# Fill products where TensorE waits, banks claimed first, and a new order of all engines, in a fused two-layer attention and feed-forward kernel

## The chip, the cores and the metric

The kernel runs on one core of a Trainium2 chip. Its time is the device time of one execution in microseconds (us); a profiled execution also gives the span, which is the time from the first to the last instruction on the core.

## The reference

Four blocks, each added to `x` (4 batches of 512 rows of 128 values, fp32). The context has 4 batches of 77 rows of 128.

```python
x = x + xattn0(layernorm(x), ctx)   # 16 heads of 8, causal mask, softmax, output projection
x = x + ffn0(layernorm(x))          # relu(x @ W1q + b1) @ W2q + b2, W1q and W2q in {-1, 0, 1}, width 512
x = x + xattn1(layernorm(x), ctx)   # one head of 128, softmax
x = x + ffn1(layernorm(x))          # (silu(x @ gate) * (x @ up)) @ down, integer weights / 127, width 384
```

## The kernel before

All data stays in the core's on-chip memory. Each batch of 512 rows is a tile of 128 partitions x 4 x 128. Nothing is scheduled at run time: every engine has one program, written out by hand as a list of steps, and semaphores tie the lists together. An engine executes its list in order, so a step that waits holds up all that stands behind it.

TensorE's list is the table in `tensor_steps`. An entry names a step, and the last number or two are the batch and the part of it. In words:

- `xT` (`turn_x`, L375): transposes the normalised rows of block `l`, batch `b` (the normalisation, "LN", is VectorE statistics, GpSimd's inverse root, and ScalarE's `x_hat` for three tiles of four).
- `q` (`project_q`, L381): the queries of block 0 for batches 1 to 3. ScalarE splits off a high part (`q_hi`, L698), VectorE the low rest (`q_lo`, L1034), and SyncE copies both into `q_stack` with 8 + 4 DMAs per batch (L351, L355). Batch 0 (`q0`) goes without DMAs.
- `s` (`scores`, L455, a mask product at L458): scores of 128 rows x 4 heads. VectorE takes their maxima (`maxima`, L1120). After 16 of them, `max_parts` and `m` (`turn_max`, L491) turn the maxima, and ScalarE and VectorE put them into `q_stack` (`take_max`, L704, L707, L1141).
- `p` (`scores_t`, L481, mask at L483): the same scores transposed, with the maxima subtracted, 10 chunks a batch. ScalarE takes `exp` (L758). `at` (L507) multiplies with the values, ScalarE copies (`copy_rows`, L716), `ab` (L517) turns back, VectorE divides (`normalise`, L1150, L1154), `oT` (L526) turns again, ScalarE copies (`copy_oT`, L722).
- `y` (`output`, L536): the last product of each of the four blocks; VectorE adds it to `x` (`residual`, L1175).
- `h` (`hidden0`, L548, L549): hidden layer of the first feed-forward block. `sim`, `pT` (L585, L594): scores and turned probabilities of block 2, with `exp1` (L780) and `copy_pT` (L803) on ScalarE. `gu` (`gate_up`, L605, L606): gate and up products of the last block, with `silu` (L795) on ScalarE and `gated` on VectorE. The silu function needs a table load (L786).

The eight banks of PSUM, into which TensorE writes, form three rings: `turn` with 2 banks, `score` and `exp` with 3 each. A step claims the next bank of its ring with `claim`: it waits until whoever read that bank last has freed it. In most steps other waits, for data, come ahead of or behind the claim. In batch 0 the score steps with group g >= 2 issue one extra product `ident16 x masks16` (128 x 320, bf16, L454) into the claimed bank; the score product overwrites it.

Of the kernel before, what the change touches and what calls it, by code (L numbers as in the profile page):

```python
# [44 lines left out]
GK = HG * KP  # L45
# [69 lines left out]
def tensor_steps():  # L115

    return [
# [30 lines left out]
    ]  # L148

# [40 lines left out]
def build(nc, x, first, early, masks, late, rows, ints, selector, out):  # L190
# [10 lines left out]
    with ExitStack() as ctx:  # L201
# [164 lines left out]
        def _(pe):  # L366
            def turn_x(l, b):
# [3 lines left out]
                ring_.claim(pe, key)  # L371
                pe.wait_ge(ln_xh, norm_at[l, b] + 1)
# [5 lines left out]
            def project_q(b):  # L378
                ER.claim(pe, ("q", b))
                ER.wait_taken(pe, ("xT", 0, b))  # L380
# [80 lines left out]
            def scores_t(b, c):  # L461

                key = ("p", b, c)
                if b == 0 and c == 0:
                    pe.wait_ge(sel_in, 16)
# [1016 lines left out]
```

## Time and profile before

| | |
|---|---|
| median of 2 timed runs | 169.33 us (167.63 and 171.03) |
| profiled execution | 166.55 us, of which the span is 164.7 us |
| TensorE (PE) busy | 150.4 us, 91% of the span |
| VectorE (DVE), ScalarE (ACT), GpSimd (POOL) busy | 109.2, 89.1 and 58.7 us |
| mean granted TensorE clock | 0.989 of full speed |

The profiled execution is 2.78 us below the median of the timed runs and 1.08 us below the faster of them. A row of a timeline gives the start of a group, its busy time, the engine, the line, and in brackets the idle time ahead of it with what ended it. The busy time of a product includes its way through the array, so the rate of TensorE is read from the distance between starts.

### The profile page before, as it was taken

The numbers are of one execution on the slowest core, as the hardware profiler recorded it, in microseconds if no ns is written. First come the engines' busy times: TensorE is split into PE (matmuls) and PEld (weight loads), VectorE is DVE, ScalarE is ACT, GpSimd is POOL, SyncE is SP. The second block draws the span as 40 slices with busy tenths as digits, with TensorE's granted clock in tenths as the row PEclk, the third lists the DMA queues.
The fourth block names the chain that finished last, engine by engine and source line by source line (L and its number), as shares of the span: only waits on it lengthen the run. The fifth ranks groups of instructions, "written<-read, shape, count | busy, mean of one in ns | idle before, by whom it ended". The sixth has DMA issues, their size and how long they took to land.

```text
span 164.7 us, 2857 instructions
## 1 busy us (share of the span) xinstructions
PE 150.4 (91%) x974; PEld 108.9 (66%) x974; DVE 109.2 (66%) x329; ACT 89.1 (54%) x194; POOL 58.7 (36%) x111
## 2 busy tenths in 40 slices
PE   7888989799999999998999989999999698999991
PEld 7634448456656635545454689798898476899891
DVE  1368969696586859585596685934595753973821
ACT  3376165584464437466682571674629858836400
POOL 3780174798000001700005925625067355050000
PEclk9999999999999999999999999999999978999999
DMA  5999243524000430000000000000000000002203
GB/s 147 348 371 224 41 108 70 159 66 105 22 4 10 103 80 4 0 0 0 0 6 0 0 0 4 0 0 4 0 0 0 0 4 0 4 0 64 68 21 106
DMA packets 6974, 8.82 MB, mean 54 GB/s; under 512 B 816, under 2 KB 5040, under 8 KB 6832
## 3 DMA queue, kind: packets, MB, share of 16 engines
q1 hardware_dynamic: 6816, 7.73, 17.2%
q0 software_dynamic: 144, 0.92, 2.4%
q8 instruction: 8, 0.13, 0.3%
q14 instruction: 6, 0.05, 0.1%
HBM read 5.23 MB, written 1.05 MB: 38 GB/s over the span
## 4 chain that ended last, share of the span: by engine, by line
PE 71%; DVE 8%; ACT 7%; DMA 5%; SPq 4%; issue 3%; DVEq 0%
PE turn L536 19%; PE turn L507 8%; PE score L455 5%; PE exp L481 5%; DMA early_sb<-in_early 3%; SPq L351 3%; PE score L585 3%; DVE max L1120 2%; DMA q_stack<-lo 2%; PE turn L517 2%; PE exp L605 2%; PE exp L606 2%; PE turn L375 2%; PE score L605 2%; PE score L606 2%
## 5 line engine op out<-in xcount | busy, mean ns | idle before, releaser
L949 POOL TENSOR_SCALAR var_eps<-mean_var 128x4 f32<-128x4 f32 x16 | 3.7, 232 | 84.3 <-DVE mean_var L1029 84.1
L1120 DVE TENSOR_REDUCE max<-score 128x4 f32<-128x308 f32 x64 | 27.2, 470 | 8.6 <-PE score L455 4.5
L758 ACT ACTIVATE probs<-exp 128x512 f32<-128x512 f32 x40 | 22.3, 597 | 8.6 <-PE exp L483 8.4
L682 ACT ACTIVATE x_hat<-x_sb,minus_mean_rstd,rstd 128x128 f32<-128x128 f32 x48 | 20.1, 484 | 10.4 <-POOL minus_mean_rstd L954 10.4
L455 PE MATMUL score<-k_stack,q_stack 96*128 96x320 f32 x64 | 23.0, 406 | 2.0 <-DMA q_stack<-lo 1.2
L481 PE MATMUL exp<-q_stack,k_stack 128*128 128x512 f32 x48 | 18.8, 451 | 0.5 <-DVE lo L1034 0.2
L1025 DVE BATCH_NORM_STATS2 bn_stats<-x_sb 128x6 f32<-128x128 f32 x64 | 13.8, 278 | 6.3 <-DMA x_sb<-in_x 6.2
L455 PEld LDWEIGHTS score<-k_stack,q_stack 96*128 96x128 f32 x64 | 11.8, 193 | 8.2 <-issue 3.8
L952 POOL TENSOR_TENSOR rstd<-var_eps,minus_half 128x4 f32<-128x4 f32 x16 | 16.6, 1037 | 0.0
L507 PE MATMUL turn<-probs,v_block 128*32 128x512 f32 x128 | 15.8, 600 | 0.1
L536 PE MATMUL turn<-w_ternary,probs 128*128 128x128 f32 x128 | 15.2, 277 | 0.0
L536 PEld LDWEIGHTS turn<-w_ternary,probs 128*128 128x128 f32 x128 | 14.6, 192 | 0.4 <-issue 0.4
L958 POOL TENSOR_SCALAR x_hat<-x_sb,mean_var,rstd 128x128 f32<-128x128 f32 x16 | 12.8, 802 | 0.0
L536 PE MATMUL turn<-down_w,probs 128*128 128x128 f32 x96 | 11.2, 275 | 0.0
L536 PEld LDWEIGHTS turn<-down_w,probs 128*128 128x128 f32 x96 | 11.0, 192 | 0.1
L1175 DVE TENSOR_TENSOR x_sb<-turn,x_bias 128x512 f32<-128x512 f32 x8 | 5.5, 688 | 8.1 <-PE turn L536 8.1
L481 PEld LDWEIGHTS exp<-q_stack,k_stack 128*128 128x128 f32 x48 | 8.8, 194 | 2.8 <-issue 1.9
L970 POOL TENSOR_TENSOR x_bias<-x_sb,rows_sb 128x512 f32<-128x512 f32 x8 | 10.1, 1284 | 0.1
L795 ACT ACTIVATE probs<-exp 128x512 f32<-128x512 f32 x12 | 6.9, 589 | 6.0 <-PE exp L606 6.0
L1039 DVE TENSOR_TENSOR lo<-turn,hi 128x512 fp32r<-128x512 f32 x8 | 5.5, 687 | 6.2 <-ACT hi L688 6.2
L716 ACT ACTIVATE attn_rows<-turn 128x512 f32<-128x512 f32 x8 | 4.8, 596 | 8.7 <-PE turn L507 8.7
L483 PEld LDWEIGHTS exp<-masks_sb 128*128 128x128 bf16 x40 | 3.8, 96 | 7.3 <-issue 5.8
(132 smaller groups left out, 301.6 us busy)
## 6 DMA issues: line engine op xcount, KB each, us to landing
q_stack<-hi SPq DMA_DIRECT2D x24, 64.0 KB, 2.0
late_sb<-in_late SPq DMA_DIRECT2D x1, 1395.5 KB, 9.3
x_sb<-in_x SPq DMA_DIRECT2D x4, 256.0 KB, 5.4
out<-x_sb SPq DMA_DIRECT2D x4, 256.0 KB, 2.3
k_stack<-in_selector POOLq DMA_DIRECT2D x1, 896.0 KB, 10.3
q_stack<-lo SPq DMA_DIRECT2D x12, 64.0 KB, 2.1
ints_sb<-in_ints SPq DMA_DIRECT2D x1, 576.0 KB, 4.3
early_sb<-in_early SPq DMA_DIRECT2D x1, 460.5 KB, 4.8
```

The source lines that it names most:

```text
L455: last = nc.tensor.matmul(o, qst[0:96, b % QSLOTS, g, t * P:(t + 1) * P], kst[0:96, b, g, 0:GK], start=True, stop=t > 0)
L481: nc.tensor.matmul(o, ks[:, col:col + P], qst[:, b % QSLOTS, 2 * u + g], start=n == 0, stop=n == len(parts) - 1)
L507: last = nc.tensor.matmul(T.bank(key)[PW * j:PW * j + PW, :], vx[:, b, n, u, j], pr[:, b % 2, HALF * u + j + n], start=n == 0, stop=n == 1)
L536: last = nc.tensor.matmul(T.bank(key)[:, t * P:(t + 1) * P], lhs(f, t), rhs[f], start=f == 0, stop=f == n - 1)
L682: last = nc.scalar.activation(xh[:, b, t], xs[:, b, t], ACT.Identity, bias=shift[:, b, t:t + 1], scale=rstd[:, b, t:t + 1])
L758: nc.scalar.activation(pr[:, b % 2, c], ER.bank(key)[:], ACT.Exp, scale=HD ** -0.5).then_inc(ER.freed_sem(key), 1)
L795: nc.scalar.activation(sg[:, n % 3], ER.bank(key)[:], ACT.Silu, scale=QSCALE).then_inc(ER.freed_sem(key), 1)
L952: nc.gpsimd.tensor_tensor(rstd[:, b], ve[:, b], half[:], ALU.pow).then_inc(ln_rstd, 1)
L958: last = nc.gpsimd.tensor_scalar(xh[:, b, t], xs[:, b, t], mv[:, b, t, 0:1], rstd[:, b, t:t + 1], ALU.subtract, ALU.mult)
L970: nc.gpsimd.tensor_tensor(xb[:, b], xs[:, b], bias.unsqueeze(1).broadcast_to([P, TILES, D]), ALU.add).then_inc(bias_done, 1)
L1025: last = nc.vector.bn_stats(stats[:, b, t], xs[:, b, t])
L1120: nc.vector.tensor_reduce(mx[:, b, t, HG * g:HG * g + HG], s_[:, :, 0:KV], AX.X, ALU.max).then_inc(SR.freed_sem(key), 1)
```

## The change

The table `STREAM` gives for 15 steps a number of fill products, 33 in all: the product `ident16 x masks16` into the bank that the step has just claimed. Nobody reads the result, since the step's own first product overwrites it. The eight at the old place (L454) are gone, so there are 25 more than before. For this every step now claims its bank first, issues its fill products, and then waits for its data; before, many steps waited for data first. The lists of TensorE, ScalarE and VectorE are reordered in many places, most of them by one or two positions. GpSimd's and SyncE's lists stay as they are.

```diff
+STREAM = {("s", 0, 1, 0): 1, ("s", 0, 0, 1): 2, ("s", 0, 3, 1): 1, ("s", 0, 1, 2): 1, ("s", 0, 3, 2): 6,
+            ("s", 0, 0, 3): 2, ("s", 0, 2, 3): 2, ("m", 0): 1, ("s", 1, 1, 3): 3, ("xT", 2, 0): 1,
+            ("xT", 2, 1): 3, ("y", 2, 1): 1, ("y", 2, 2): 6, ("xT", 2, 3): 2, ("gu", 0, 2): 1}
+            def stream(bank, step):
+                for _ in range(STREAM.get(step, 0)):
+                    nc.tensor.matmul(bank[:, 0:GK], ident16, masks16, start=True, stop=True)
...
             def scores(b, t, g):
                 key = ("s", b, t, g)
+                SR.claim(pe, key)
+                stream(SR.bank(key), key)
...
-                SR.claim(pe, key)
                 o = SR.bank(key)[:, 0:GK]
-                if b == 0 and g >= 2:
-                    nc.tensor.matmul(o, ident16, masks16, start=True, stop=True)
...
+            def claim_output(l, b):
+                key = ("y", l, b)
+                T.claim(pe, key)
+                stream(T.bank(key), key)
...
                 elif st[:2] == ("y", 2):
+                    claim_output(2, b)
                     ER.wait_taken(pe, ("pT", b))
```

Two lines of the table of TensorE's steps, before and after, from where batch 0 hands over to batch 1: the first transposed scores `("p", 0, 0)` now stand ahead of `("s", 1, 0, 0)`.

```diff
-        ("s", 0, 2, 3), ("s", 0, 3, 3), ("xT", 0, 2), ("v0", 0), ("m", 0), ("v0", 1), ("s", 1, 0, 0), ("p", 0, 0),
+        ("s", 0, 2, 3), ("s", 0, 3, 3), ("xT", 0, 2), ("v0", 0), ("m", 0), ("v0", 1), ("p", 0, 0), ("s", 1, 0, 0),
```

Near the end, `("pT", 3)` now stands ahead of `("gu", 0, 2)`:

```diff
-        ("sim", 3), ("gu", 0, 0), ("gu", 0, 1), ("xT", 3, 1), ("gu", 0, 2), ("pT", 3), ("y", 2, 3), ("gu", 1, 0),
+        ("gu", 0, 1), ("xT", 3, 1), ("pT", 3), ("gu", 0, 2), ("y", 2, 3), ("gu", 1, 0), ("gu", 1, 1), ("gu", 1, 2),
```

In VectorE's list, among others, `q_lo(1)` and `ln_begin(1, 1)` move back, and `residual(0, 0)` moves ahead of the last maxima of batch 2:

```diff
             queries0_lo(3)
+            maxima(0, 0, 2)
             ln_begin(0, 2)
+            keys_lo(1)
             q_lo(1)
-            maxima(0, 0, 2)
             maxima(0, 1, 2)
-            keys_lo(1)
...
+            residual(0, 0)
             maxima(2, 3, 3)
             max_parts(2)
-            residual(0, 0)
             take_max(2)
...
             x_lo(1, 0)
-            ln_begin(1, 1)
             residual(0, 2)
             copy_keys1(("kq",), kq)
+            ln_begin(1, 1)
             ln_begin(1, 2)
-            relu(0, (1,))
             normalise(3, 0)
             normalise(3, 1)
+            relu(0, (1,))
             relu(0, (3,))
```

On TensorE, where the first queries by DMA are made. L381 is the query product of batch 1, L454 the old extra product. Before:

```order
L455 MATMUL score<-k_stack,q_stack 128x320 x3
L454 MATMUL score<-masks_sb 128x320
L455 MATMUL score<-k_stack,q_stack 128x320
L458 MATMUL score<-masks_sb 128x320
L381 MATMUL exp<-x_hatT,early_sb 128x512
L454 MATMUL score<-masks_sb 128x320
L455 MATMUL score<-k_stack,q_stack 128x320
```

After, with the lines moved by the added code (L466 is the score product, L469 the mask, L375 a fill product, L393 the query product):

```order
L466 MATMUL score<-k_stack,q_stack 128x320 x2
L375 MATMUL score<-masks_sb 128x320
L466 MATMUL score<-k_stack,q_stack 128x320
L393 MATMUL exp<-x_hatT,early_sb 128x512
L466 MATMUL score<-k_stack,q_stack 128x320
L469 MATMUL score<-masks_sb 128x320
L375 MATMUL score<-masks_sb 128x320
L466 MATMUL score<-k_stack,q_stack 128x320
```

The query product stands ahead of the scores with group 2 now, and a fill product stands ahead of the last score in front of it.

On TensorE between the first block's last attention products and its end (hidden layer of the first feed-forward block, `ab`, `bq`, `oT`). Before, from the last of `at`:

```order
L507 MATMUL turn<-probs,v_block 32x512 x8
L548 MATMUL exp<-hi,w_ternary 128x512
L549 MATMUL exp<-lo,w_ternary 128x512
L548 MATMUL score<-hi,w_ternary 128x512
L549 MATMUL score<-lo,w_ternary 128x512
L548 MATMUL exp<-hi,w_ternary 128x512
L549 MATMUL exp<-lo,w_ternary 128x512
L548 MATMUL score<-hi,w_ternary 128x512
L549 MATMUL score<-lo,w_ternary 128x512
L517 MATMUL turn<-first_sb,attn_rows 128x128 x8
L562 MATMUL score<-k1T,bq_columns 128x308
L526 MATMUL turn<-first_sb,attn 128x128 x4
```

After (L569 and L570 are the hidden layer, L531 the `ab`, L583 the `bq`, L541 the `oT`):

```order
L520 MATMUL turn<-probs,v_block 32x512 x8
L569 MATMUL exp<-hi,w_ternary 128x512
L570 MATMUL exp<-lo,w_ternary 128x512
L569 MATMUL score<-hi,w_ternary 128x512
L570 MATMUL score<-lo,w_ternary 128x512
L531 MATMUL turn<-first_sb,attn_rows 128x128 x8
L569 MATMUL exp<-hi,w_ternary 128x512
L570 MATMUL exp<-lo,w_ternary 128x512
L569 MATMUL score<-hi,w_ternary 128x512
L570 MATMUL score<-lo,w_ternary 128x512
L583 MATMUL score<-k1T,bq_columns 128x308
L541 MATMUL turn<-first_sb,attn 128x128 x4
```

The two `ab` stand behind the second hidden part and no longer behind the fourth; two hidden parts now lie between `ab` and the `oT` that needs their result.

On TensorE from the third turned probabilities to the last block's first products. Before:

```order
L594 MATMUL exp<-first_sb,probs 77x128 x4
L536 MATMUL turn<-v,probs 128x128 x4
L375 MATMUL exp<-first_sb,x_hat 128x128 x4
L581 MATMUL score<-bq_k,one_32nd 128x320
L585 MATMUL score<-wq_k,x_hatT 128x77 x4
```

After (L617 is `pT`, L556 the output product, L603 and L607 `sim`, L631 and L632 `gate_up`, L386 the transpose):

```order
L617 MATMUL exp<-first_sb,probs 77x128 x4
L375 MATMUL turn<-masks_sb 128x320 x6
L556 MATMUL turn<-v,probs 128x128 x4
L375 MATMUL exp<-masks_sb 128x320 x2
L386 MATMUL exp<-first_sb,x_hat 128x128 x4
L603 MATMUL score<-bq_k,one_32nd 128x320
L607 MATMUL score<-wq_k,x_hatT 128x77 x4
```

Six fill products stand ahead of the output product of batch 2, and two ahead of the transpose behind it.

## Rows read from the trace of the kernel before

**Rows 1.** The page: span, busy time of the engines, granted clock in 40 slices.

```profile
span 164.7 us, 2857 instructions
...
PE 150.4 (91%) x974; PEld 108.9 (66%) x974; DVE 109.2 (66%) x329; ACT 89.1 (54%) x194; POOL 58.7 (36%) x111
...
PEclk9999999999999999999999999999999978999999
```

**Rows 2.** One stretch of a table by stretches: busy us by engine, granted clock.

```profile
133.80:137.20 3.40, 3.40 (x12) 2.82 (x12) 1.97 (x11) 2.85 (x12) 1.05 (x4) 0.50 0.01 2
```

**Rows 3.** Timeline of TensorE, 15 to 31 us.

```profile
15.88 1.18 PE L455 MATMUL score<-k_stack,q_stack 96*128 96x320 f32 x3 [0.52 <-DVE max L1120]
...
17.55 1.02 PE L381 MATMUL exp<-x_hatT,early_sb 128*128 128x512 f32 x2
...
22.48 0.30 PE L454 MATMUL score<-masks_sb 128*128 128x320 bf16 x1
...
22.77 0.31 PE L454 MATMUL score<-masks_sb 128*128 128x320 bf16 x1
...
29.91 0.41 PE L455 MATMUL score<-k_stack,q_stack 96*128 96x320 f32 x1 [1.16 <-DMA q_stack<-lo]
...
30.20 0.51 PE L481 MATMUL exp<-q_stack,k_stack 128*128 128x512 f32 x1
```

**Rows 4.** Timelines of ScalarE, VectorE and the DMA queue, and the chain, 18 to 30 us.

```profile
18.61 0.69 ACT L698 ACTIVATE hi<-exp,early_sb 128x512 fp32r<-128x512 f32 x1 [2.92 <-PE exp L381]
...
19.88 0.75 DVE L1034 SCALAR_TENSOR_TENSOR lo<-exp,early_sb,hi 128x512 fp32r<-128x512 f32 x1
...
21.43 0.63 DVE L1048 TENSOR_TENSOR probs<-exp,probs 32x462 fp32r<-32x462 f32 x1
...
24.36 3.85 SPq L355 DMA_DIRECT2D q_stack<-lo  x4
...
26.27 3.60 DMA q_stack<-lo
```

**Rows 5.** Timeline of all engines, 33 to 36 us.

```profile
33.45 1.38 PE L455 MATMUL score<-k_stack,q_stack 96*128 96x320 f32 x4
...
34.28 0.74 DVE L1034 SCALAR_TENSOR_TENSOR lo<-exp,early_sb,hi 128x512 fp32r<-128x512 f32 x1
...
35.08 0.49 PE L481 MATMUL exp<-q_stack,k_stack 128*128 128x512 f32 x1 [0.25 <-DVE lo L1034]
```

**Rows 6.** Timelines of TensorE and VectorE, 54 to 60 us.

```profile
54.52 0.63 PE L526 MATMUL turn<-first_sb,attn 128*128 128x128 f32 x4 [0.39 <-DVE attn L1154]
...
58.77 0.68 DVE L1175 TENSOR_TENSOR x_sb<-turn,x_bias 128x512 f32<-128x512 f32 x1
...
59.51 0.66 PE L491 MATMUL turn<-first_sb,max_hi_lo 128*128 128x128 f32 x4 [0.21 <-DVE x_sb L1175]
```

**Rows 7.** Timelines of TensorE and ScalarE, 95 to 98 us.

```profile
95.17 0.63 PE L526 MATMUL turn<-first_sb,attn 128*128 128x128 f32 x4 [0.77 <-DVE attn L1154]
...
95.84 0.69 ACT L722 ACTIVATE attn0T<-turn,late_sb 128x512 f32<-128x512 f32 x1 [2.48 <-PE turn L526]
...
96.91 0.69 ACT L769 ACTIVATE probs<-exp,late_sb 128x512 f32<-128x512 f32 x1
```

**Rows 8.** Timelines of TensorE and ScalarE, 129 to 141 us.

```profile
129.39 0.63 PE L594 MATMUL exp<-first_sb,probs 128*77 128x128 f32 x4 [0.86 <-ACT probs L780]
130.70 1.16 PE L536 MATMUL turn<-v,probs 77*128 77x128 f32 x8 [0.68 <-ACT probs L803]
...
135.42 0.63 PE L605 MATMUL score<-hi,gate_up_w 128*128 128x512 f32 x1
...
136.79 1.28 ACT L786 ACT_TABLE_LOAD   x1
...
138.54 0.40 PE L605 MATMUL score<-hi,gate_up_w 128*128 128x512 f32 x1
...
140.29 0.94 PE L536 MATMUL turn<-v,probs 77*128 77x128 f32 x6 [0.68 <-ACT probs L803]
```

More of the change, by code:

```diff
@@ L371, in turn_x @@
                 ring_.claim(pe, key)
+                stream(ring_.bank(key), key)
                 pe.wait_ge(ln_xh, norm_at[l, b] + 1)
@@ L379, in project_q @@
                 ER.claim(pe, ("q", b))
+                stream(ER.bank(("q", b)), ("q", b))
                 ER.wait_taken(pe, ("xT", 0, b))
@@ L463, in scores_t @@
                 key = ("p", b, c)
+                ER.claim(pe, key)
+                stream(ER.bank(key), key)
                 if b == 0 and c == 0:
@@ L473, in scores_t @@
                         T.wait_taken(pe, ("m", b))
-                ER.claim(pe, key)
                 o = ER.bank(key)[:]
@@ L514, in turn_rows @@
                 T.claim(pe, key)
+                stream(T.bank(key), key)
                 T.wait_taken(pe, ("at", b, u))
@@ L522, in turn_attended @@
                 T.claim(pe, key)
+                stream(T.bank(key), key)
                 for u in range(2):
@@ L527, in turn_attended @@
                 last.then_inc(T.full_sem(key), 1)
+            def claim_output(l, b):
+                key = ("y", l, b)
+                T.claim(pe, key)
+                stream(T.bank(key), key)
             def output(l, b, lhs, rhs):
                 key = ("y", l, b)
-                T.claim(pe, key)
                 n = len(rhs)
@@ L540, in hidden0 @@
             def hidden0(b, f):
+                ring_ = SR if f % 2 else ER
+                key = ("h", b, f)
+                ring_.claim(pe, key)
+                stream(ring_.bank(key), key)
                 if f == 0:
@@ L544, in hidden0 @@
                         pe.wait_ge(wq_done, 2)
-                ring_ = SR if f % 2 else ER
-                key = ("h", b, f)
-                ring_.claim(pe, key)
                 nc.tensor.matmul(ring_.bank(key)[:], w1q[:, f * P:(f + 1) * P], hi[:, b], start=True, stop=False)
@@ L575, in sim1 @@
                 SR.claim(pe, key)
+                stream(SR.bank(key), key)
                 if b == 0:
@@ L591, in turn_probs1 @@
                 ER.claim(pe, key)
+                stream(ER.bank(key), key)
                 SR.wait_taken(pe, ("sim", b))
@@ L597, in gate_up @@
             def gate_up(b, f):
+                ER.claim(pe, ("gate", b, f))
+                stream(ER.bank(("gate", b, f)), ("gu", b, f))
                 if f == 0:
@@ L602, in gate_up @@
                 for ring_, key, col in ((ER, ("gate", b, f), 0), (SR, ("up", b, f), 384)):
-                    ring_.claim(pe, key)
+                    if col:
+                        ring_.claim(pe, key)
                     w = gu_w[:, col + f * P:col + (f + 1) * P]
@@ L656, in _ @@
                 elif st[:2] == ("y", 0):
+                    claim_output(0, b)
                     T.wait_taken(pe, ("oT", b))
@@ L659, in _ @@
                 elif st[:2] == ("y", 1):
+                    claim_output(1, b)
                     for f in range(F0):
@@ L669, in _ @@
                 elif st[:2] == ("y", 3):
+                    claim_output(3, b)
                     for f in range(F1):
@@ L816, in _ @@
             x_hat(0, 2)
+            copy_xT(0, 2)
             place_keys_rest(2)
-            copy_xT(0, 2)
             take_max(0)
@@ L831, in _ @@
             take_max(1)
+            copy_rows(0, 0)
             exp(0, 9)
             exp(1, 0)
-            copy_rows(0, 0)
             copy_xT(0, 3)
@@ L837, in _ @@
             exp(1, 2)
+            copy_rows(0, 1)
+            act.wait_ge(late_in, 16)
             exp(1, 3)
-            copy_rows(0, 1)
             q_hi(3)
             exp(1, 4)
-            act.wait_ge(late_in, 16)
+            exp(1, 5)
             copy_oT(0)
-            exp(1, 5)
             exp(1, 6)
@@ L849, in _ @@
             exp(1, 9)
+            copy_rows(1, 0)
             exp(2, 0)
             exp(2, 1)
-            copy_rows(1, 0)
             exp(2, 2)
@@ L857, in _ @@
             exp(2, 5)
+            x_hat(1, 0)
             exp(2, 6)
             exp(2, 7)
-            x_hat(1, 0)
             exp(2, 8)
@@ L867, in _ @@
             exp(3, 1)
+            copy_rows(2, 1)
             exp(3, 2)
-            copy_rows(2, 1)
             exp(3, 3)
@@ L875, in _ @@
             exp(3, 7)
+            exp(3, 8)
+            exp(3, 9)
             x_hi(1, 0)
-            exp(3, 8)
             copy_rows(3, 0)
-            exp(3, 9)
             copy_rows(3, 1)
@@ L891, in _ @@
             x_hi(1, 3)
-            x_hat(2, 0)
             relu(2, (0,))
             relu(2, (2,))
+            x_hat(2, 0)
             copy_xT(2, 0)
+            x_hat(2, 1)
             relu(3, (0,))
+            exp1(0)
             relu(3, (2,))
-            exp1(0)
-            x_hat(2, 1)
             copy_pT(0)
@@ L907, in _ @@
             exp1(2)
-            x_hi(3, 0)
             copy_pT(2)
             x_hat(2, 3)
+            x_hi(3, 0)
             copy_xT(2, 3)
@@ L919, in _ @@
             silu(0, (2,))
+            x_hat(3, 2)
             silu(1, (0,))
-            x_hat(3, 2)
             silu(1, (1,))
+            silu(1, (2,))
             x_hi(3, 2)
-            silu(1, (2,))
             silu(2, (0,))
@@ L927, in _ @@
             silu(2, (1,))
+            x_hi(3, 3)
             silu(2, (2,))
-            x_hi(3, 3)
             silu(3, (0,))
@@ L1246, in _ @@
             maxima(0, 1, 0)
+            maxima(0, 2, 0)
             queries0_lo(2)
-            maxima(0, 2, 0)
             maxima(0, 3, 0)
@@ L1300, in _ @@
             maxima(2, 1, 1)
+            maxima(2, 1, 2)
             q_lo(3)
-            maxima(2, 1, 2)
             maxima(2, 1, 3)
@@ L1318, in _ @@
             maxima(3, 0, 2)
-            ln_begin(1, 0)
             maxima(3, 0, 3)
@@ L1322, in _ @@
             maxima(3, 1, 1)
+            ln_begin(1, 0)
             maxima(3, 1, 2)
@@ L1327, in _ @@
             maxima(3, 2, 1)
+            normalise(1, 1)
             maxima(3, 2, 2)
-            normalise(1, 1)
             maxima(3, 2, 3)
@@ L1342, in _ @@
             x_lo(1, 0)
-            ln_begin(1, 1)
             residual(0, 2)
             copy_keys1(("kq",), kq)
+            ln_begin(1, 1)
             ln_begin(1, 2)
-            relu(0, (1,))
             normalise(3, 0)
             normalise(3, 1)
+            relu(0, (1,))
             relu(0, (3,))
+            x_lo(1, 1)
+            residual(0, 3)
+            values1()
+            ln_begin(1, 3)
             split_bq(("bq",))
-            x_lo(1, 1)
-            values1()
-            residual(0, 3)
-            ln_begin(1, 3)
             residual(1, 0)
             x_lo(1, 2)
+            ln_begin(2, 0)
             relu(1, (1,))
-            ln_begin(2, 0)
             relu(1, (3,))
+            x_lo(1, 3)
             relu(2, (1,))
-            x_lo(1, 3)
+            relu(2, (3,))
             residual(1, 1)
-            relu(2, (3,))
             ln_begin(2, 1)
@@ L1367, in _ @@
             sums1(0)
+            relu(3, (1,))
             residual(1, 2)
-            relu(3, (1,))
             relu(3, (3,))
@@ L1375, in _ @@
             residual(1, 3)
-            sums1(1)
             ln_begin(2, 3)
             softmax1(2)
+            sums1(1)
             residual(2, 1)
+            ln_begin(3, 1)
+            sums1(2)
             x_lo(3, 0)
-            sums1(2)
-            ln_begin(3, 1)
             residual(2, 2)
@@ L1389, in _ @@
             gated(0, (1,))
+            sums1(3)
             gated(0, (2,))
@@ L1392, in _ @@
             ln_begin(3, 3)
+            x_lo(3, 2)
             gated(1, (0,))
             gated(1, (1,))
-            x_lo(3, 2)
+            gated(1, (2,))
             residual(3, 0)
-            gated(1, (2,))
+            gated(2, (0,))
             x_lo(3, 3)
-            gated(2, (0,))
             gated(2, (1,))
-            residual(3, 1)
             gated(2, (2,))
@@ L1404, in _ @@
             gated(3, (1,))
+            residual(3, 1)
             gated(3, (2,))
```

3 lines of the change are left out of this document (1 added, 2 removed), and 52 rows, old and new, of the table n.

## The prediction

> **What bounds the kernel now.** The page comes first: TensorE is busy for 150.4 us of 164.7, VectorE for 109.2 and ScalarE for 89.1 [rows 1], so the question is what TensorE waits for, and only gaps in its list are worth anything. They are read from TensorE's timeline: look there for the bracket behind a row, which says how long TensorE stood idle and what ended it. A busy row includes the way through the array, so a bracket of 0.39 us is a somewhat longer gap from one stream to the next. The gaps lie in five places. First, the scores of batch 1 wait 1.16 us for a DMA [rows 3]; going back, the chain is the query product at 17.55, ScalarE's high part at 18.61, eight DMA issues, four more from 24.36, and a last transfer that takes 3.60 us [rows 3, 4]. Second, a transposed score at 35.08 waits for VectorE's low part of the next queries [rows 5]. Third, `oT` at 54.52 waits 0.39 us for the division, and the turned maxima at 59.51 wait for a residual that frees their bank [rows 6]. Fourth, `oT` at 95.17 waits 0.77 us for the same kind of division [rows 7]. Fifth, three waits of 0.86, 0.68 and 0.68 us around the end of block 2 [rows 8], and with them the only stretch in which the granted clock is at its lower level (0.50 of full speed, so 1.2 of 2.4 GHz): 133.80 to 137.20, the two slices with 7 and 8 on the page [rows 1, 2]. It comes right after the two longest waits of that place. From the row at 140.29 on I found no further bracket until the end, so what TensorE gains ahead of it comes out at the end.
>
> **Part 1, the fill products and the clock.** Two scores with a fill product ahead of each start 0.29 us apart, at 22.48 and 22.77 [rows 3]. Each pair is two streams of 320 columns, so I price a fill product at 0.15 us, an estimate, half of that distance. The eight old ones go and 33 come: 25 x 0.15 = 3.75 us if none were hidden, nothing if all are. Which of them are hidden is decided by what ends last at their step. They stand behind the claim of the bank. Where the data come later than the bank, they lie inside the wait: the six ahead of the second output of block 2 cost 0.9 us, and between the start of `pT` at 129.39 and that output at 130.70 [rows 8] there are 1.31 us, of which four short transposes take about 0.4. So they fit almost exactly. Where the bank is what ends the wait, they come after it: the fifteen in batch 0 stand there (TensorE's idle time at 15.88 is ended by a maximum that frees a bank [rows 3]). There VectorE's maxima set the pace and the ring of three banks lets TensorE be a little late, so I count them at nothing; the old eight stood there too. If that cover goes, they cost up to 0.15 us each. For the three ahead of the transposes of batch 1 in block 2 I found no bracket; 3 x 0.15 = 0.45 is their price. I count 0.3 us for all exposed fill products together; bounds 0 and 3.75.
>
> What they can win is the low stretch. It lasts 3.40 us, so at full speed its work would take half: the bound is 1.7 us. A product of 512 columns there is busy 0.63 us, against 0.40 at 138.54 [rows 8]. But ScalarE must still run `exp1`, the table load of 1.28 us at 136.79, a silu and `copy_pT` before the output at 140.29 can start, so most of that gain meets a wait. I count 0.4 us, the part in which the scores ahead of `exp1` end earlier. The other edit of this place, `pT` ahead of the third gate product, lets `copy_pT` run behind that product; it can save up to the 0.68 us of the row at 140.29, and I count 0.4. Together 0.8 us, between 0 and 2.4.
>
> By the Trainium skill, page "TensorE: Matmul & The Clock Gate", section "Part 1: The HAM clock gate", the throttled clock is the default state and activity releases it, and the moment of the change is not tied to the kernel's start, so that it moves from run to run. The trace agrees so far as a low stretch follows two long waits [rows 2, 8]; by this rule the stretch could come in another place or not at all in either kernel, which is the second rival below.
>
> **Part 2, the hand-over to batch 1.** The query product moves ahead of a group of scores. The last score in front of it starts about 16.65 (the third of the row at 15.88 [rows 3]); with a fill product of 0.15 and its own stream the query product can start at about 17.0, not 17.55: 0.55 us. ScalarE had been idle for 2.92 us before `q_hi` [rows 4], so that follows at once, and so do the twelve DMA issues, since SyncE had nothing else. If the slow last transfer of 3.60 us does not start earlier, nothing of it is won. The first `p` moves into the wait for the DMA and takes its roughly 0.35 us off the path; its own data, the turned maxima, are there by then. Sum 0.9, bounds 0 and 0.9; I take 0.85.
>
> The price of this part is a moved step: `q_lo(1)` now stands behind one maximum, `ln_begin(0, 2)` and `keys_lo(1)` on VectorE. Before it ran at 19.88 for 0.75 us; `keys_lo(1)` ran at 21.43 for 0.63 [rows 4], so the low part would be ready at about 22.06 + 0.75 = 22.8. SyncE wants it at 24.36 - 0.55 = 23.8. One microsecond of cover is left. If it goes, SyncE's queue waits, with the four low transfers, the integer weights and the next batch's copies behind it, and TensorE waits for it at the first scores.
>
> **Part 3, the other waits in the middle.** At 35.08 the gap from the row before (the last of four scores that end at 34.83) is 0.25 us [rows 5]; the low part of the second queries comes earlier because that product stands one step earlier and ScalarE is early with it: 0.2, bounds 0 and 0.4. The `oT` of 0.39 us [rows 6]: its `ab` stands ahead of two more scores now, and the division is done in time: 0.4 with the shorter waits before it, bounds 0 and 0.6. The 0.21 us at 59.51: the residual at 58.77 that frees the bank moves ahead of the last maximum and the `max_parts` of batch 2 [rows 6]: 0.2, bounds 0 and 0.35. There the turned maxima themselves are late next.
>
> **Part 4, the wait at 95.17.** The two `ab` move two hidden parts forward, about 0.9 us of TensorE's work, which covers the 0.77 us of the bracket [rows 7]. Behind it `copy_oT` at 95.84 and the relu at 96.91 come earlier on ScalarE, and the long output products behind wait for that relu. Against it, VectorE's `ln_begin(1, 1)` moves behind the residual of batch 2, so ScalarE's normalisation of batch 1, which stands ahead of the relu, comes later than it did, about when the `oT` ends. I take 0.7; the bounds are -0.5, if ScalarE waits for it longer than the `oT` is early, and 1.1, the bracket with the gaps that the list of starts shows beside it.
>
> The claims ahead of the data waits cost nothing by themselves: a step needs both, in either order. On the other moved steps of VectorE and ScalarE I found none whose reader is close.
>
> **Sum.** 0.85 + 0.2 + 0.4 + 0.2 + 0.7 + 0.8 - 0.3 = 2.85 us off the profiled execution: 166.55 - 2.85 = 163.7 us, 1.7% less. The median of the timed runs is 169.33 us, 2.78 above the profiled execution; with the same ratio it goes to 169.33 x 163.7 / 166.55 = 166.4 us. Of the two runs one is 1.08 above the profile and one 4.48, so the median itself is loose by some 1.5 us.
>
> **Rivals.** (a) More than that. There are more gaps of the same kind, under 0.4 us each, which I left out, and the timed runs may hold more low stretches than the profiled one: the two differ by 3.4 us. With the upper bounds of parts 1 to 4 (0.9 + 0.4 + 0.6 + 0.35 + 1.1 + 2.4 = 5.75) two thirds kept is 3.8 us, and one low stretch fewer in the timed runs is another 0.7: 164.8 us. For it: the gaps are all waits, and no engine but TensorE is above 66%. Against it: an order that closes one gap opens others.
>
> (b) The lead is lost on the way. The copies of the queries go through twelve DMA issues in a row for each of three batches, from 24.36 the last four of the first take 3.85 us [rows 4], and a lead of TensorE does not hurry them; and the clock falls in another place, which gives back up to 1.7 us. Then only part 4 and half of part 1 stay: about 1 us, 168.3.
>
> (c) Slower. The fill products are not hidden: a step whose data and bank are there pays for them in full, and by then the waits that they were meant for are gone because the new order has closed them. All 25 more cost 3.75 us; they decide as soon as the order wins less than that. With an order that wins nothing it is 173.1 us, over 2% slower. Against it: six of the 33 stand ahead of the row with 0.68 us at 130.70 [rows 8], and fifteen where VectorE sets the pace.
> By the Trainium skill, page "TensorE: Matmul & The Clock Gate", section "Part 2: What happens when you issue a matmul", products stay in program order and only weight loads are pulled ahead, so a step behind unneeded products cannot pass them. The starts in rows 3 agree: each score follows its fill product.
>
> **How the numbers follow.** Forecast 166.4 us with a chance of 0.50, of which 0.15 lies over 2% faster; (a) 0.25, all of it over 2%; (b) 0.19, within 2%; (c) 0.06. A measurement of this kernel tells about 2% from no change. Faster by over 2% (under 165.9) is 0.40, within 2% 0.54, slower by over 2% 0.06. The range goes from 163.2, a little under (a), to 169.3, a little above (b).
>
> **What would show it.** In the profile after: the first score of batch 1 behind the first `p`, and at about 29.4; no bracket at the `oT` of batches 0 and 3; no stretch at half clock around 130 to 137, with six rows of fill products ahead of the second output of block 2; the output of batch 3 of block 2 at about 137.5 and nothing idle behind it. Wrong would be: brackets at the same steps as before, a wait of SyncE for VectorE's low part, a maximum that starts late because of a fill product, or a TensorE that is early at 90 us and no earlier at 140.

## The result, and the profile after

The changed kernel takes 162.77 us (median of 11 timed runs, 162.35 to 163.27); the kernel before took 168.73 us on the same chip (10 runs, 167.36 to 171.75). The ratio is 0.9687 with a 95% interval of 0.9657 to 0.9718, so 3.1% faster. The forecast was 166.4 us and most likely within 2%; the time lies 0.4 us under the lower end of the range. (A ratio leaves out runs that are over 1.5% above the fastest of their kernel; medians, lists and clocks below hold all runs.)

The page of the changed kernel, the lines that answer to [rows 1]:

```profile
span 160.6 us, 2903 instructions
...
PE 150.5 (94%) x999; PEld 110.3 (69%) x999; DVE 109.2 (68%) x329; ACT 88.9 (55%) x194; POOL 59.0 (37%) x111
...
PEclk9999999999999999999999999999999999999999
```

The span is 4.1 us shorter at the same busy time of TensorE, and no slice is below 9 on the clock's line. The stretch of [rows 2] runs at the higher level (2.4 GHz; the clock is the last figure but two):

```profile
133.80:137.20 3.40, 2.13 (x15) 1.83 (x15) 1.67 (x3) 3.39 (x8) 1.65 (x3) 1.00 0.00 0
```

What TensorE waits for in the changed kernel (engine, line, awaited; us in total, times, longest):

```profile
PE exp L375 <- ACT probs L825: 1.3, 1, 1.3
PE score L466 <- DVE max L1150: 1.0, 3, 0.5
PE turn L637 <- POOL ones L967: 1.0, 1, 1.0
PE turn L504 <- ACT attn_rows L746: 0.8, 1, 0.8
PE exp L617 <- ACT probs L810: 0.8, 1, 0.8
...
PE turn L504 <- DVE max_hi_lo L1162: 0.3, 1, 0.3
```

The wait for the query DMA, the low part of the queries and the divisions are gone from this list. The first line is new: the third gate product waits for a silu.

TensorE's timeline at the hand-over, at the two `oT`, and around the end of block 2:

```profile
16.51 0.42 PE L466 MATMUL score<-k_stack,q_stack 96*128 96x320 f32 x1 [0.49 <-DVE max L1150]
...
17.19 1.02 PE L393 MATMUL exp<-x_hatT,early_sb 128*128 128x512 f32 x2
...
28.62 0.48 PE L493 MATMUL exp<-q_stack,k_stack 128*128 128x512 f32 x1
...
28.98 0.39 PE L466 MATMUL score<-k_stack,q_stack 96*128 96x320 f32 x1
...
33.68 0.48 PE L493 MATMUL exp<-q_stack,k_stack 128*128 128x512 f32 x1
...
52.53 0.63 PE L541 MATMUL turn<-first_sb,attn 128*128 128x128 f32 x4
...
57.60 0.63 PE L504 MATMUL turn<-first_sb,max_hi_lo 128*128 128x128 f32 x4 [0.30 <-DVE max_hi_lo L1162]
...
91.82 0.63 PE L541 MATMUL turn<-first_sb,attn 128*128 128x128 f32 x4
...
125.95 0.63 PE L617 MATMUL exp<-first_sb,probs 128*77 128x128 f32 x4 [0.77 <-ACT probs L810]
126.42 0.98 PE L375 MATMUL turn<-masks_sb 128*128 128x320 bf16 x6
127.26 1.16 PE L556 MATMUL turn<-v,probs 77*128 77x128 f32 x8
...
133.17 0.63 PE L617 MATMUL exp<-first_sb,probs 128*77 128x128 f32 x4
135.07 0.31 PE L375 MATMUL exp<-masks_sb 128*128 128x320 bf16 x1 [1.27 <-ACT probs L825]
...
136.14 1.11 PE L556 MATMUL turn<-v,probs 77*128 77x128 f32 x8
```

Against the rows of before, the same step starts earlier by: 0.93 us at the first score of batch 1 (29.91 [rows 3]), 1.40 at the transposed score of [rows 5], 1.99 at the first `oT` (54.52 [rows 6]), 1.91 at the next turned maxima (59.51 [rows 6]), 3.35 at the last `oT` (95.17 [rows 7]), 3.44 at the third `pT` (129.39 [rows 8]) and 4.15 at the output of batch 3 (140.29 [rows 8]). The lead is kept and grows. At the end of block 2 the clock's gain is cut by the new wait; ScalarE's rows say why (timeline, ScalarE):

```profile
133.04 1.28 ACT L816 ACT_TABLE_LOAD   x1
...
134.45 0.57 ACT L825 ACTIVATE probs<-exp 128x512 f32<-128x512 f32 x1
...
135.40 0.57 ACT L833 ACTIVATE probs<-exp 77x512 f32<-77x512 f32 x1
```

The table load ahead of silu ends at 134.32, then come silu and a high part; TensorE, which has nothing else to do, stands in front of them for 1.27 us, and so gives back part of what it had won.

### The profile page after: what moved, and what is told of

It reads as the page before. It is cut to its first block, busy times and chain, and to the rows that moved or that the text cites. A ratio compares the mean times of both kernels' runs of the same rounds, so it can differ in the third digit from the quotient of the medians.

```text
span 160.6 us, 2903 instructions
## 1 busy us (share of the span) xinstructions
PE 150.5 (94%) x999; PEld 110.3 (69%) x999; DVE 109.2 (68%) x329; ACT 88.9 (55%) x194; POOL 59.0 (37%) x111
## 4 chain that ended last, share of the span: by engine, by line
PE 86%; DVE 5%; ACT 5%; issue 2%; POOL 0%; DVEq 0%; POOLq 0%
PE turn L556 20%; PE turn L520 8%; PE exp L493 7%; PE score L466 7%; PE turn L637 4%; PE score L607 3%; PE score L437 3%; PE exp L422 2%; PE turn L531 2%; DVE max L1150 2%; PE exp L393 2%; PE exp L413 2%; PE exp L386 2%; PE turn L386 2%; PE exp L408 2%
## 5 line engine op out<-in xcount | busy, mean ns | idle before, releaser
L466 PE MATMUL score<-k_stack,q_stack 96*128 96x320 f32 x64 | 22.9, 405 | 1.3 <-DVE max L1150 1.0
L493 PE MATMUL exp<-q_stack,k_stack 128*128 128x512 f32 x48 | 19.5, 459 | 0.1
L466 PEld LDWEIGHTS score<-k_stack,q_stack 96*128 96x128 f32 x64 | 11.8, 194 | 6.2 <-DVE max L1150 2.7
L556 PE MATMUL turn<-w_ternary,probs 128*128 128x128 f32 x128 | 15.2, 277 | 0.0
L556 PEld LDWEIGHTS turn<-w_ternary,probs 128*128 128x128 f32 x128 | 14.6, 192 | 0.4 <-issue 0.3
L556 PE MATMUL turn<-down_w,probs 128*128 128x128 f32 x96 | 11.2, 275 | 0.0
L556 PEld LDWEIGHTS turn<-down_w,probs 128*128 128x128 f32 x96 | 11.0, 192 | 0.1
L1265 DVE SCALAR_TENSOR_TENSOR probs<-score,probs 128x512 f32<-128x512 f32 x12 | 7.8, 681 | 1.7 <-ACT probs L825 1.6
```

The costliest lines, as they stand in the source:

```text
L466: last = nc.tensor.matmul(o, qst[0:96, b % QSLOTS, g, t * P:(t + 1) * P], kst[0:96, b, g, 0:GK], start=True, stop=t > 0)
L493: nc.tensor.matmul(o, ks[:, col:col + P], qst[:, b % QSLOTS, 2 * u + g], start=n == 0, stop=n == len(parts) - 1)
L556: last = nc.tensor.matmul(T.bank(key)[:, t * P:(t + 1) * P], lhs(f, t), rhs[f], start=f == 0, stop=f == n - 1)
L1265: nc.vector.scalar_tensor_tensor(hT[:, b % 2, f], SR.bank(key)[:], QSCALE * QSCALE, sg[:, (b * F1 + f) % 3], ALU.mult, ALU.mult)\
```

## The experiments

**Theories.** Theory 1: the timed runs of the kernel before lose time in stretches at the lower clock, more of them than its one profile shows, and the fill products remove these. Theory 2: the timed runs vary because of the DMA at the hand-over, whose last transfer was slow in the profile [rows 4]; the new order gets out of its way. A second question is how the order's gain divides over its steps.

### Clock and order taken apart

**The kernel before once more**, no edit, so that each run's clock is seen.

> The kernel before, unchanged, so that each timed run shows its granted clock. Theory 1 (the timed runs of before lose time to stretches at the lower clock, more of them than the profiled execution shows): clocks between 0.96 and 1.00, and the slower runs have the lower clocks; a run at 171 has a mean clock 0.02 or more below one at 167.4. Theory 2 (they lose it at the hand-over to batch 1, where the first scores wait for a DMA): the clock of a run says nothing of its time, and runs with a clock of 0.99 are found at 167 and at 171 alike.

168.22 us (13 runs, 165.91 to 173.21), ratio 1.0018 [0.9953, 1.0083]. The time goes with the mean granted clock: 165.91 us at 0.998, 167.51 at 0.987, 167.87 at 0.979, 169.78 at 0.970, 171.31 at 0.960, 173.21 at 0.940. That last one is the profiled execution; the clock's line of its page:

```profile
PEclk9957996999999999999999999999999755999999
```

Three low stretches, two of them early, where the profile before had none. By the Trainium skill, page "TensorE: Matmul & The Clock Gate", section "Part 1: The HAM clock gate", the count of slow products differs from run to run because the moment of the change isn't tied to the kernel's start; these runs agree so far as the clock differs from run to run. What the Trainium skill's page puts under 1% of a typical kernel's span is the ramp after the start; the returns to the lower clock in the middle of this kernel cost more, about 2.7 us of 168.73, or 1.6% (the table below). This execution also has its own row for the first score of batch 1, which stands at 29.91 in [rows 3]:

```profile
33.91 0.41 PE L455 MATMUL score<-k_stack,q_stack 96*128 96x320 f32 x1 [0.59 <-DMA q_stack<-lo]
```

**New order, no fill products, and new order, the old eight.** In both, only the table is changed:

```diff
-STREAM = {("s", 0, 1, 0): 1, ("s", 0, 0, 1): 2, ...}
+STREAM = {}
```

> The new order of all engines with no fill product at all. Theory 1: as with the old eight in the second half, and low stretches in batch 0 as well: 164 to 167, spread over 2 us. Theory 2: 162.3 to 163.3, spread under 1 us; if fill products cost time where they stand, up to 0.3 us less than the changed kernel.

167.55 us (12 runs, 165.99 to 170.47), ratio 0.9994 [0.9944, 1.0043]: without them the new order shows no gain, and the median lies half a microsecond above the range of theory 1. The clock is 0.929 to 0.978, in no run higher, and that uses up what the order wins.

> The new order of all engines with the eight old fill products in place of the 33. Theory 1: low stretches come back in the second half, the profile shows a span of 161 to 162.5, the timed median is 163.5 to 165 and spreads by 2 us or more, with lower clocks. Theory 2: median within 0.5 us of the changed kernel (162.3 to 163.3), spread under 1 us.

164.18 us (6 runs, 162.61 to 165.41), ratio 0.9793 [0.9705, 0.9881]: 162.61 at 0.999, four at 0.979 between 163.7 and 164.34, 165.41 at 0.969, as theory 1 expected.

The clock's line, first of no fill products, then of the old eight:

```profile
PEclk9999995579999999999999999999999999999999
```

```profile
PEclk9999999999999999999999999999999857999999
```

**Old order, new table.** The step lists of TensorE, ScalarE and VectorE are those of before, the 33 fill products and the early claims stay:

```diff
-        ("v0", 1), ("p", 0, 0), ("s", 1, 0, 0), ...
+        ("v0", 1), ("s", 1, 0, 0), ("p", 0, 0), ...
```

> The old order of TensorE, ScalarE and VectorE with the table of 33 fill products and the claims ahead of the data waits. Theory 1: the lead of the order (about 3.3 us in the profiles) is gone, the spread with it: 165.5 to 167, spread under 1.5 us, clocks at 0.995 and above. Theory 2: 167.5 to 169.5, spread as of before (4 us).

166.06 us (12 runs, 165.4 to 170.44), ratio 0.9943 [0.9878, 1.0009], so by the ratio no change. Seven of the twelve have a clock of 0.996 or more and lie between 165.4 and 166.15, median 165.67; five have 0.967 to 0.99, so the small spread that theory 1 expected came only among the seven. Its hand-over, in the list of the DMA queue and on TensorE:

```profile
25.79 2.49 SPq L360 DMA_DIRECT2D q_stack<-lo  x4
```

```profile
29.77 0.38 PE L466 MATMUL score<-k_stack,q_stack 96*128 96x320 f32 x1 [0.34 <-issue]
```

In the old order the four issues take 2.49 us here, not 3.85 [rows 4], and TensorE stands 0.34 us, not 1.16 [rows 3]. One of the four took 1.95 us in the profile before (durations min/median/max in ns):

```profile
L355 SPq DMA_DIRECT2D q_stack<-lo x4: 588/594/1946, 24.4 to 26.3; - x4
```

A long issue by itself is not rare: one of the eight ahead of these four takes 1.33 us here, and 1.35 us in the changed kernel. But the second execution of the kernel before has none, and waits 0.59 us for the same DMA (33.91 above). So about half of the 1.16 us belonged to one execution, as far as a second one that ran at a lower clock can show it.

Theory 2 falls: with this old hand-over in place the runs at a high clock agree within 0.75 us, and what is spread is spread with the clock.

**The two halves of the table**, 19 fill products up to batch 1 (`s`, `m`), or the 14 from the second `xT` of block 2 on:

```diff
+STREAM = {("s", 0, 1, 0): 1, ("s", 0, 0, 1): 2, ..., ("m", 0): 1, ("s", 1, 1, 3): 3}
```

> The changed kernel with only its 19 fill products in batch 0 and at the hand-over (the score steps and the first turned maxima); the 14 in blocks 2 and 3 are out. If the late 14 keep the clock up where the profile of before lost it (133.8 to 137.2): clocks of 0.97 to 0.99 in most runs, low stretches in the profile behind 125 us only, median 163.5 to 164.5. If they are not needed because the new order keeps TensorE busy: 162.3 to 163.3 with clocks at 0.996 and above.

162.98 us (5 runs, 162.25 to 164.08), ratio 0.9696 [0.963, 0.9763]: three at 0.997 or more, two at 0.978 and 0.979 (164.02, 164.08). That is the time of the second expectation and, in two runs, the clock of the first; where those two lost it is not known, as the profiled execution is one at a high clock.

```diff
+STREAM = {("xT", 2, 0): 1, ("xT", 2, 1): 3, ("y", 2, 1): 1, ("y", 2, 2): 6, ("xT", 2, 3): 2, ("gu", 0, 2): 1}
```

> The changed kernel with only the 14 fill products in blocks 2 and 3. If the early ones are the greater part: low stretches between 15 and 36 us, clocks 0.96 to 0.98, median 165 to 167. If the late ones alone do it: 162.3 to 163.3.

166.97 us (5 runs, 162.88 to 167.01): one at 0.997 (162.88), four between 0.968 and 0.978. The same stretch of both (its length, then busy us of TensorE, its weight loads, VectorE, ScalarE, GpSimd with counts, then the clock), early fill products first:

```profile
26.90:33.70 6.80, 6.56 (x43) 4.55 (x42) 6.56 (x23) 5.77 (x11) 3.54 (x8) 1.00 0.37 107
```

```profile
26.90:33.70 6.80, 6.80 (x29) 5.53 (x27) 4.60 (x18) 3.75 (x7) 3.43 (x8) 0.50 0.36 103
```

Without the early ones this stretch runs at 1.2 GHz and TensorE gets through 29 products instead of 43. What the engine did before is in TensorE's timeline of the kernel with the late ones alone: four waits between the scores of batch 0 for maxima that free a bank, 2.0 us in all, against one of 0.49 in the changed kernel.

```profile
14.72 0.41 PE L464 MATMUL score<-k_stack,q_stack 96*128 96x320 f32 x1 [0.28 <-DVE max L1148]
...
16.78 0.80 PE L464 MATMUL score<-k_stack,q_stack 96*128 96x320 f32 x2 [0.76 <-DVE max L1148]
...
23.54 0.41 PE L464 MATMUL score<-k_stack,q_stack 96*128 96x320 f32 x1 [0.30 <-DVE max L1148]
...
24.78 1.19 PE L464 MATMUL score<-k_stack,q_stack 96*128 96x320 f32 x3 [0.67 <-DVE max L1148]
```

**The kernels side by side.** "High clock" is a run with a mean of 0.996 or more. For the kernel before, all 64 runs of which the clock is known are counted. The runs come from several chips: the kernels with 0 and 8 fill products in the new order and those in the old order ran on one chip, the two halves of the table on another. The five runs of before at a high clock were all on the first, in 44; two other chips gave none in 20. The changed kernel ran on the chip of the result only. There the clocks of the kernel before aren't known, but its fastest of ten runs, 167.36 us, is a microsecond above all five that ran at a high clock elsewhere, so that chip doesn't give every kernel a high clock.

| order, fill products | runs at high clock | their median, us | median of all, us |
|---|---|---|---|
| before, 8 | 5 of 64 | 166.06 | 168.22 (the 13 runs above) |
| before, 33 | 7 of 12 | 165.67 | 166.06 |
| new, 0 | 0 of 12 | none | 167.55 |
| new, 8 | 1 of 6 | 162.61 | 164.18 |
| new, 14 late | 1 of 5 | 162.88 | 166.97 |
| new, 19 early | 3 of 5 | 162.63 | 162.98 |
| new, 33 | 12 of 12 | 162.75 | 162.77 |

At a high clock the number of fill products makes no difference that these few runs show (162.6 to 162.9 in the new order), up to 33 of them, and neither does the chip. They decide how many executions have the high clock; the claims come first in the kernel without fill products too, so the claims alone don't. Whether the late 14 are needed beside the early 19 rests on two runs of five. So 168.73 - 162.77 = 5.96 us divides into 168.73 - 166.06 = 2.7 for the clock, 166.06 - 165.67 = 0.4 for table and claims at the same clock, and 165.67 - 162.75 = 2.9 for the order. The first of these sets the median of one chip against runs of another: with the other medians of the kernel before on record, 168.22 to 170.05, it would be 2.2 to 4.0. The 0.4 is small against the spread of its seven and five runs, which overlap.

### The order's steps, and the price of a fill product

**The hand-over put back**: `q` of batch 1 behind a score, the first `p` behind the first score of batch 1.

```diff
-        ("q", 1), ("s", 0, 0, 2), ... ("p", 0, 0), ("s", 1, 0, 0),
+        ("s", 0, 0, 2), ("q", 1), ... ("s", 1, 0, 0), ("p", 0, 0),
```

> The changed kernel with the query product of batch 1 back behind the scores of group 2 and the first transposed scores back behind the first scores of batch 1. As predicted (part 2, 0.85 us): 163.4 to 163.9 at full clock. If the later order absorbs it: under 163.0. If the lead of the middle hangs on it too: over 164.2.

163.25 us (4 runs, 162.96 to 164.6), ratio 0.9702 [0.9634, 0.977]; three at a high clock, median 163.01, 0.26 above the changed kernel. On TensorE:

```profile
17.03 0.76 PE L466 MATMUL score<-k_stack,q_stack 96*128 96x320 f32 x2
17.78 1.02 PE L393 MATMUL exp<-x_hatT,early_sb 128*128 128x512 f32 x2
...
29.22 0.38 PE L466 MATMUL score<-k_stack,q_stack 96*128 96x320 f32 x1 [0.26 <-issue]
...
29.86 0.39 PE L466 MATMUL score<-k_stack,q_stack 96*128 96x320 f32 x1
```

The second score of batch 1 is at 29.86 against 29.26; 0.09 us of that was there before the query product. So the step is worth 0.3 to 0.5 us, not 0.85.

**The `ab` of batch 3 put back** behind the fourth hidden part, and on VectorE `ln_begin(1, 1)` and the relu where they were:

```diff
-        ("h", 0, 1), ("ab", 3, 0), ("ab", 3, 1), ("h", 0, 2), ("h", 0, 3),
+        ("h", 0, 1), ("h", 0, 2), ("h", 0, 3), ("ab", 3, 0), ("ab", 3, 1),
```

> The changed kernel with both ab of batch 3 back behind the fourth hidden part, and the statistics of batch 1 and the relu of VectorE back at their old places. As predicted (part 4, 0.7 us): 163.2 to 163.8 at full clock. If the statistics that moved back cost as much as the ab won: no change, 162.4 to 163.0.

163.43 us (4 runs, 163.31 to 163.51, all at clock 1.0), ratio 0.9696 [0.9646, 0.9746]: 0.7 above the changed kernel. The bracket of [rows 7] is back at its old size:

```profile
92.96 0.63 PE L541 MATMUL turn<-first_sb,attn 128*128 128x128 f32 x4 [0.77 <-DVE attn L1184]
```

**All three engines' lists between the second and third turned maxima put back** (on TensorE `p` of batch 1, `at` and `ab` of batch 0; on VectorE `residual(0, 0)` among them):

```diff
-        ("at", 0, 1, 0), ("at", 0, 1, 1), ("q", 3), ... ("ab", 0, 1), ("p", 1, 4), ("s", 2, 2, 1), ("p", 1, 5),
+        ("s", 2, 1, 0), ("q", 3), ... ("p", 1, 5), ("ab", 0, 1), ("p", 1, 6), ("s", 2, 2, 1),
```

> The changed kernel with the lists of TensorE, VectorE and ScalarE between the turned maxima of batch 1 and those of batch 2 (the take of the maxima on the other two) as they were before. As predicted in part 3 (0.4 for the oT, 0.2 for the residual): 163.2 to 163.6, with the lead lost between 45 and 58 us. If the middle made little of the lead: 162.5 to 163.0.

163.72 us (5 runs, 162.6 to 164.06, all at a high clock), ratio 0.9657 [0.9601, 0.9713]: 0.97 above by the medians, a little over the expected range. In its profile `oT` has its bracket again and is 1.28 us later than in the changed kernel:

```profile
53.81 0.63 PE L539 MATMUL turn<-first_sb,attn 128*128 128x128 f32 x4 [0.40 <-DVE attn L1182]
```

But at the second turned maxima, where the old lists begin, it is already 0.66 us later (41.78 against 41.12), as its first product that needs loaded data starts at 7.82 us, not 7.11. That leaves 0.6; with runs this far apart (one of them, 162.6, is as fast as the changed kernel) the lists are worth 0.6 to 1.0.

**`pT` of batch 3 put back** behind the third gate product:

```diff
-        ("xT", 3, 1), ("pT", 3), ("gu", 0, 2), ("y", 2, 3),
+        ("xT", 3, 1), ("gu", 0, 2), ("pT", 3), ("y", 2, 3),
```

> The changed kernel with the turned probabilities of batch 3 back behind the third gate product. As predicted (0.4 us): 163.0 to 163.4. If the wait for the silu behind the table load, 1.54 us between the starts in the changed kernel, holds up the same steps either way: no change, 162.4 to 163.0.

164.05 us (5 runs, 163.2 to 165.09), ratio 0.9691 [0.9628, 0.9754]. The two at a high clock are at 163.2 and 163.24, 0.5 above the changed kernel; three others have 0.986 to 0.99. TensorE's timeline of its profile, and the stretch behind it:

```profile
134.76 0.66 PE L617 MATMUL exp<-first_sb,probs 128*77 128x128 f32 x4 [0.73 <-ACT probs L825]
136.20 1.15 PE L556 MATMUL turn<-v,probs 77*128 77x128 f32 x8 [0.78 <-ACT probs L833]
137.09 0.70 PE L631 MATMUL exp<-hi,gate_up_w 128*128 128x512 f32 x1
```

```profile
137.17:140.59 3.42, 3.42 (x11) 2.65 (x10) 3.11 (x15) 2.19 (x5) 0.16 (x1) 0.50 0.00 0
```

Two waits in a row, 0.73 and 0.78, in place of one of 1.27, and behind them the lower clock in this execution, as in three of the five runs. That closing a wait here also keeps the clock fits this, but rests on the one profile.

**All counts of the table doubled**, 66 fill products:

```diff
+STREAM = {("s", 0, 1, 0): 2, ("s", 0, 0, 1): 4, ..., ("y", 2, 2): 12, ("xT", 2, 3): 4, ("gu", 0, 2): 2}
```

> The changed kernel with every number of the table doubled: 66 fill products. If a fill product costs 0.15 us where it is not covered (the estimate of part 1) and the second 33 find no wait left: 33 x 0.15 = 5 us, so 167 to 168. If most lie in waits that have room, or behind VectorE's pace: 163.0 to 164.5, with the loss at the outputs and transposes of block 2 and none in batch 0.

166.58 us (5 runs, 165.79 to 167.71), ratio 0.9836 [0.9765, 0.9906]; four at a high clock, median 166.23, so 3.5 us above the changed kernel, or 0.11 us for each of the 33 more. On TensorE, ahead of a score of batch 0:

```profile
23.13 1.80 PE L373 MATMUL score<-masks_sb 128*128 128x320 bf16 x12
24.66 0.41 PE L464 MATMUL score<-k_stack,q_stack 96*128 96x320 f32 x1
```

Twelve in a row take 1.53 us from start to start, 0.13 each, so a part of the second set is still covered. Batch 0 loses too, against the expectation: its first product that needs loaded data is 0.26 us later than in the changed kernel, the first score of batch 1 is 1.37 later (30.35 against 28.98). Most of the waits have no room for a second set.

**Two more waits**: `m` of batch 3 two steps later; and the output of batch 3 ahead of the third gate product, whose partner, the third up product, goes into the wait, with `copy_pT(3)` right behind the table load:

```diff
-        ("at", 2, 0, 1), ("m", 3), ("k1",), ("p", 2, 9), ... ("pT", 3), ("gu", 0, 2), ("y", 2, 3),
+        ("at", 2, 0, 1), ("k1",), ("p", 2, 9), ("m", 3), ... ("pT", 3), ("y", 2, 3), ("gu", 0, 2),
```

> The changed kernel with two waits that are left in its profile filled: the copy of the turned probabilities of batch 3 ahead of the first silu, their output product ahead of the third gate product, and the third up product in the wait for the table load (0.5 us); and the keys of block 2 and one chunk of scores in the 0.81 us ahead of the turned maxima of batch 3, one more chunk ahead of the attention products behind them (0.3 to 0.7 us). If the waits are worth what they show: 161.6 to 162.1. If ScalarE or the take of the maxima holds the next step all the same: 162.4 to 163.

163.25 us (6 runs, 162.75 to 166.06), ratio 0.9649 [0.9592, 0.9707]: not faster than the changed kernel (four of the six at a high clock, median 163.1). TensorE's waits:

```profile
PE exp L406 <- DMA early_sb<-in_early: 1.6, 1, 1.6
...
PE turn L554 <- ACT probs L841: 0.9, 1, 0.9
PE exp L491 <- ACT q_stack L742: 0.8, 1, 0.8
```

Each wait went over to the next step: the first transposed score waits 0.8 for `take_max`, the output 0.9 for `copy_pT` behind the table load.

## Why the prediction was wrong

**The step that failed** is the last one of the sum, "with the same ratio it goes to 169.33 x 163.7 / 166.55 = 166.4 us". It took the 2.78 us between the profiled execution and the timed runs for something that any kernel of this form has. They were mostly the lower clock: the kernel before has 166.06 at a high clock, and the changed one has no run below 0.996 and a median 0.4 us above its own profiled execution (162.41). So the clock's term, 0.4 us from the one stretch that the profile showed, was about 2.7 us in the median of the timed runs. Of the 3.6 us by which the forecast lies too high, this step makes 166.4 - 163.7 = 2.7. The other 0.9, 163.7 against 162.77, are in the sum: 0.5 in place of 0.4 from the profiled execution to the runs at a high clock, a gain of 0.4 for table and claims in place of a cost of 0.3, and 2.9 in place of 2.75 for the order. Rival (a) named the mechanism, with 0.7 us more for the timed runs, and stopped at 164.8.

That the one stretch cost only 0.4 or 0.5 isn't shown either. Eight other runs of the kernel before, at clocks of 0.986 to 0.989, took 167.25 to 168.56 us, 1.2 to 2.5 above those at a high clock. The profiled execution had an early start besides: its first product that needs loaded data starts at 6.67 us, earlier than in every other profile here (6.82 to 7.92).

**Part 1, price and cover.** "Counted at nothing" for the fifteen in batch 0 holds, and the 0.3 us of exposed ones was not seen. The estimate of 0.15 us for a product was near: 0.13 from start to start where twelve stand in a row, and 0.11 as the mean loss of the second set. Rival (c) needed them exposed; only the doubled table shows that. What this part missed is where they work: I looked for their use at the end of block 2, where the profile showed a low stretch, but the 19 early ones matter more, in a place where that profile showed none. (Its "second output of block 2" is the third in order, that of batch 2.)

**Part 2** was too large: 0.85 against 0.3 to 0.5. The row of 1.16 us held an issue of 1.95 us, and a second execution of the same kernel waits 0.59 there. The cover of `q_lo` did hold: no wait for it is in the list of the changed kernel.

**Parts 3 and 4, and `pT`.** The bracket at 54.52 and the residual were put at 0.6; the lists around them, which hold other moved steps too, measured 0.6 to 1.0. The residual's 0.2 is not part of that: from the first `oT` to the next turned maxima it is 4.99 us before, 5.07 in the changed kernel and 5.05 with the lists put back, since a wait of 0.30 for the maxima themselves took the place of the 0.21, as the last sentence of Part 3 feared. The last `ab` was put at 0.7 and measured 0.7, together with `ln_begin(1, 1)` and the relu; `pT` at 0.4 and measured 0.5.

**The sum of the order's terms** was 0.85 + 0.2 + 0.4 + 0.2 + 0.7 + 0.4 = 2.75 against 2.9 measured. That is nearer than its parts: the four undone pieces give 2.4 by the medians (0.26, 0.68, 0.97 and 0.47), the hand-over less than its term and the middle more, so some of the agreement is luck. The rest of 0.5, with the wait at 35.08 in it, was not undone by itself and stays open. Rival (b), a lead lost on the way, didn't come: 3.35 us at 91.82 became 4.15 at 136.14. A lower clock in another place came in none of the changed kernel's 12 runs, but with 33 products in three of five runs with `pT` put back, in two of six of the last experiment and in one of four with the hand-over put back: the margin is small.

## What to carry to other kernels

Before a profile's time is set against timed runs, read the granted clock of every run: a profile that lies below the median can be one that was spared what the runs suffer from, and this may differ with the change. Where an engine must wait often and shortly, work that nobody reads, put into the waits and no longer than they are, can hold the clock at no cost; here the order of the steps was worth 2.9 us and the clock 2.7, and without the fill products the order alone showed nothing. What a wait of one profiled execution costs the kernel is known only when a second execution has it too.

## What the runs showed of the hardware

- The start moves by more than some steps of the order are worth: the first product that needs `early_sb` starts at 6.67 us in the profile before, 7.92 in the second profile of the same kernel, 7.11 in the changed kernel and 7.85 in the last experiment. How much of that reaches the end was not tried.
- The clock can fall to its lower level with no long wait ahead of it: in the kernel with the 14 late fill products alone, TensorE's waits between the scores of batch 0 are 0.28, 0.76, 0.30 and 0.67 us, and from 26.90 to 33.70 the clock is 0.50.
- A stretch of TensorE at half clock can cost less than half its length. A straight line through time and mean clock of the 64 runs of the kernel before rises by 1.2 us for each 0.01 of the clock, and 0.01 of 165 us is 3.3 us at half clock; that is 0.37 us for each, an estimate, where half would be 0.5. With the table in the old order (12 runs) the line gives the full half, 1.7 us for each 0.01. That waits for other engines, such as the table load of 1.28 us, take up the rest is argued from the changed kernel's new wait, not tried by itself.
